# Decoder layer in fp32: a rotated order of products in the soft-MoE stage, its ending moved into the last chunk, and dispatch weights from one exponential

### Which function is being tuned?

```python
x = _layernorm(x + attn(x))                      # B=64, S=128, D=256, 16 heads
x = _layernorm(x + cross_attn(x, ctx_1024, mask))
# the stage that the diff touches; N=64 experts of P=32 slots, NP = N*P = 2048
logits   = einsum('bmd,dnp->bmnp', x, phi)
dispatch = softmax(logits, axis=0)               # over the 64 batches
combine  = softmax(logits.reshape(b, m, n*p), axis=-1)   # over the 2048 slots
slots    = einsum('bmd,bmnp->bnpd', x, dispatch)
y        = einsum('bnpd,nde->bnpe', slots, W) + bias
out      = einsum('bnpd,bmnp->bmd', y, combine)
x = _layernorm(x + out)
```

### Which lines change?

In TensorE's loop body the order of the six parts is rotated: the transposes of the combine weights and the logits now stand between the first slot sums and the second pair of experts, and the output product closes the step. The transposes lag one step more (T_LAG), in the step of their output product. ScalarE reads the logits in the middle of its body instead of at the end, and makes the combine exponentials in two halves around the second readings; VectorE takes the maxima in the same step, in the middle, and accumulates the output at the end of its body. GpSimd's multiplication by the reciprocal sum is gone: the dispatch weights are exp(logit - (maximum + ln(sum))), for which ScalarE takes one Ln per chunk. The running row maximum is held in two buffers without a copy. The ending works on quads of 4 batches, each in the steps after its last output product, so 15 of the 16 quads are treated while the products of the last chunk still run; the residual rows are loaded into freed slots of the logits' ring.

```diff
-        S_LAG, Y_LAG, C_LAG, O_LAG = D_LAG + 1, D_LAG + 2, D_LAG + 2, D_LAG + 3
+        S_LAG, Y_LAG, C_LAG, T_LAG, O_LAG = D_LAG + 1, D_LAG + 2, D_LAG + 2, D_LAG + 3, D_LAG + 3
+        RES_FREE = NALL - RINGQ + RES_SLOTS
+        ADD_AT, SQUARE_AT, VAR_AT, NORM_AT, STORE_AT = (NALL - NQ + O_LAG + n for n in (1, 1, 2, 3, 4))
+        T_LAST = NQ + STORE_AT
+        def final_at(t, offset):
+            return t - offset if 0 <= t - offset < NQ else None
...
 # TensorE
-                y, s, c, o, l = (quad_at(t, lag) for lag in (Y_LAG, S_LAG, C_LAG, O_LAG, 0))
+                y, s, c, o, l = (quad_at(t, lag) for lag in (Y_LAG, S_LAG, T_LAG, O_LAG, 0))
                 if y is not None:
                     expert_pair(y, 0)
                 if s is not None:
                     slot_sums(s, 0)
-                if o is not None:
-                    out_product(o)
+                if c is not None:
+                    turn_combine(c)
+                if l is not None:
+                    logits_of(l)
                 if y is not None:
                     expert_pair(y, 1)
                 if s is not None:
                     slot_sums(s, 1)
-                if l is not None:
-                    logits_of(l)
-                if c is not None:
-                    turn_combine(c)
+                if o is not None:
+                    out_product(o)
...
 # ScalarE, the new order of its body (waits left out)
+                y_hi(y, 0); slots_hi(s, 0)
+                (turned) f_cT[HI] <- b_cT          # was first
+                (d) f_d <- exp(f_d)                # was second
+                (e) f_e <- exp(f_e)
+                (l) logits <- b_logits             # was last, behind expert_hi and phi_hi
+                combine(c, 0)
+                (d) f_dp[HI] <- f_d
+                y_hi(y, 1); slots_hi(s, 1)
+                combine(c, 1)
+                if k is not None:
+                    squares_of(k)
...
+                n = chunk_at(t, SUM_AT)
+                if n is not None:
+                    act.wait_ge(sig["f_sum"], n + 1)
+                    if n:
+                        act.wait_ge(sig["f_shift"], n)
+                    nc.scalar.activation(f_log, f_sum, ACT.Ln).then_inc(sig["f_log"], 1)
...
 # VectorE
-                nc.vector.reciprocal(f_rsum[:, c % 2], f_sum).then_inc(sig["f_rsum"], 1)
+            def dispatch_shift(c):
+                dve.wait_ge(sig["f_log"], c + 1)
+                if c >= 2:
+                    dve.wait_ge(sig["f_d_shifted"], (c - 1) * NQ)
+                nc.vector.tensor_tensor(f_shift[:, c % 2], f_max[:, c % 2], f_log, ALU.add).then_inc(sig["f_shift"], 1)
...
+            for t in range(T_LAST):
+                l, before, e, s, y, turned, o = (quad_at(t, lag) for lag in (0, 1, E_LAG + 1, S_LAG, Y_LAG, T_LAG, O_LAG))
+                dispatch_shift(c); y_lo(y, 0); slots_lo(s, 0)
+                (turned) f_cT[LO] <- b_cT - f_cT[HI]
+                between(t, before, e)
+                row_scales(added); add_rows(added, 0)
+                maxima(l); row_maxima(l)
+                add_rows(added, 1); means_of(added)
+                y_lo(y, 1); slots_lo(s, 1)
+                normalise(normed, 0); variance_of(squared)
+                for j in range(Q4):
+                    accumulate(o, j)
+                normalise(normed, 1)
...
 # GpSimd
-                    pool.tensor_tensor(f_d, logits[:, d % RINGQ], over_quad(f_max[:, d // NQ % 2]), ALU.subtract).then_inc(sig["f_d_shifted"], 1)
+                    pool.tensor_tensor(f_d, logits[:, d % RINGQ], over_quad(f_shift[:, d // NQ % 2]), ALU.subtract).then_inc(sig["f_d_shifted"], 1)
...
-                if d is not None:
-                    pool.wait_ge(sig["f_d_exp"], d + 1)
-                    pool.wait_ge(sig["f_rsum"], d // NQ + 1)
-                    pool.tensor_tensor(f_d, f_d, over_quad(f_rsum[:, d // NQ % 2]), ALU.mult).then_inc(sig["f_dispatch"], 1)
```

More of the change, by code:

```diff
@@ L288, in decoder_layer @@
         f_factor = carve([GROUPS, P])
[L289 to L292, removed]
+        f_max, f_shift = carve([2, P]), carve([2, P])
+        f_sum, f_log = carve([P]), carve([P])
+        f_rowdiff = carve([B])
+        f_chunkmax, f_rowmax = carve([2, B]), carve([2, B])
         f_neg, f_keep = carve([2, B]), carve([2, B])
@@ L456, in _ @@
                     load_xt(l + 2)
[L458 to L468, removed]
+                k = final_at(t, ADD_AT - 2)
+                if k is not None:
+                    if k == 0:
+                        sp.wait_ge(sig["f_combine"], 2 * RES_FREE)
+                        sp.wait_ge(sig["f_d_shifted"], RES_FREE)
+                    if k >= RES:
+                        sp.wait_ge(sig["f_added"], Q4 * (k - RES + 1))
+                    load_rows(k)
+                k = final_at(t, STORE_AT)
+                if k is not None:
+                    sp.wait_ge(sig["f_normed"], Q4 * (k + 1))
+                    sp.dma_start(out[k * Q4:(k + 1) * Q4].rearrange("b s d -> s b d"), acc[:, k * Q4:(k + 1) * Q4, 0:D]).then_inc(sig["out_stored"], DMA)
+            sp.wait_ge(sig["out_stored"], DMA * NQ)
         @block.tensor
@@ L901, in combine @@
                     act.wait_ge(sig["f_cT_psum"], c)
-                for j in range(Q4):
+                for j in (2 * half, 2 * half + 1):
                     b = c % NQ * Q4 + j
@@ L919, in slots_hi, with squares_of @@
                                      b_slots[:, :].rearrange("p (b x n) -> p b x n", b=Q4, x=EC), COPY).then_inc(sig["f_slots_hi"], 1)
-            phi_hi(0)
-            for t in range(T_END):
-                l, e, d, s, y, c, turned = (quad_at(t, lag) for lag in (0, E_LAG, D_LAG, S_LAG, Y_LAG, C_LAG, C_LAG + 1))
+            def squares_of(k):
+                act.wait_ge(sig["f_negmean"], k + 1)
+                for j in range(Q4):
+                    if Q4 * k + j > 1:
+                        act.wait_ge(sig["f_squares"], Q4 * k + j - 1)
+                    nc.scalar.activation(norm_junk[:, j % 2], acc[:, Q4 * k + j, 0:D], ACT.Square, bias=n_negmean[:, k, j:j + 1],
+                                         accum_out=n_squares[:, k, j:j + 1]).then_inc(sig["f_squares"], 1)
+            phi_hi(0)
+            for t in range(T_LAST):
+                l, e, d, s, y, c, turned = (quad_at(t, lag) for lag in (0, E_LAG, D_LAG, S_LAG, Y_LAG, C_LAG, T_LAG))
+                if y is not None:
+                    y_hi(y, 0)
+                if s is not None:
+                    slots_hi(s, 0)
                 if turned is not None:
@@ L962, in _ @@
                     phi_hi(c)
[L963 to L976, removed]
         @block.vector
@@ L1325, in slots_lo, with row_scales @@
                                         f_slT[:, s % 2, HI, h].rearrange("p x b n -> p b x n"), ALU.subtract).then_inc(sig["f_slots_lo"], 1)
-            phi_lo(0)
[L1328 to L1331, removed]
+            def row_scales(k):
+                dve.wait_ge(sig["f_acc"], Q4 * (NALL - NQ + k + 1))
+                rows = slice(Q4 * k, Q4 * (k + 1))
+                if k == 0:
+                    dve.wait_ge(sig["f_combine"], 2 * RES_FREE)
+                    dve.wait_ge(sig["f_d_shifted"], RES_FREE)
+                nc.vector.reciprocal(n_rsum[:, k], acc[:, rows, D:DA].rearrange("p b o -> p (b o)")).then_inc(sig["f_n_rsum"], 1)
@@ new lines, in add_rows @@
+            def add_rows(k, half):
+                dve.wait_ge(sig["f_n_rsum"], k + 1)
+                dve.wait_ge(sig[f"f_res{k % RES}"], DMA * (k // RES + 1))
+                for j in (2 * half, 2 * half + 1):
+                    b = Q4 * k + j
+                    nc.vector.scalar_tensor_tensor(acc[:, b, 0:D], acc[:, b, 0:D], n_rsum[:, k, j:j + 1], res_ring[:, k % RES, j],
+                                                   ALU.mult, ALU.add, accum_out=n_total[:, k, j:j + 1]).then_inc(sig["f_added"], 1)
@@ new lines, in means_of, with variance_of, normalise @@
+            def means_of(k):
+                dve.wait_ge(sig["f_added"], Q4 * (k + 1))
+                nc.vector.tensor_scalar(n_negmean[:, k], n_total[:, k], -1.0 / D, None, ALU.mult).then_inc(sig["f_negmean"], 1)
+            def variance_of(k):
+                dve.wait_ge(sig["f_squares"], Q4 * (k + 1))
+                nc.vector.tensor_scalar(n_veps[:, k], n_squares[:, k], 1.0 / D, LN_EPS, ALU.mult, ALU.add).then_inc(sig["f_veps"], 1)
+            def normalise(k, half):
+                dve.wait_ge(sig["f_rstd"], k + 1)
+                for j in (2 * half, 2 * half + 1):
+                    b = Q4 * k + j
+                    nc.vector.tensor_scalar(acc[:, b, 0:D], acc[:, b, 0:D], n_negmean[:, k, j:j + 1], n_rstd[:, k, j:j + 1],
+                                            ALU.add, ALU.mult).then_inc(sig["f_normed"], 1)
@@ new lines, in _ @@
+            phi_lo(0)
+            for t in range(T_LAST):
```

(50 more changed lines are left out.)

79 lines of the change are left out of this document (38 added, 41 removed).

### What did one profiled run look like?

One profiled execution on the slowest core, in us unless ns is written; L12 is line 12 of the kernel. 1 busy time (PEld: TensorE's weight loads), 2 busy tenths in 40 slices (PEclk: granted clock), 3 DMA queues, 4 the chain that ended last, 5 costly groups with the idle time before them and its releaser, 6 DMA issues.

```text
span 4380.4 us, 152441 instructions
## 1 busy us (share of the span) xinstructions
PE 3814.0 (87%) x50434; PEld 3090.7 (71%) x50434; DVE 3463.9 (79%) x10770; ACT 3458.3 (79%) x11325; POOL 2522.3 (58%) x2126
## 2 busy tenths in 40 slices
PE   5888888888888888887489999999999999999982
PEld 3566666666666666664378888888888888888871
DVE  4777777777777777787478888888888888888866
ACT  4988888888888888897367777777777777777764
POOL 1344444444444444445477777777777777777741
PEclk9999999999999999998799999999999999999996
DMA  1222222222222222222444444444444444444324
GB/s 54 72 71 72 66 74 68 74 66 77 65 77 65 73 70 70 70 70 74 126 140 142 139 143 136 143 138 144 138 135 143 136 138 147 136 144 135 100 74 159
DMA packets 544477, 455.99 MB, mean 104 GB/s; under 512 B 45505, under 2 KB 535745, under 8 KB 544065
## 3 DMA queue, kind: packets, MB, share of 16 engines
q1 hardware_dynamic: 544064, 450.28, 33.4%
HBM read 391.38 MB, written 33.55 MB: 97 GB/s over the span
## 4 chain that ended last, share of the span: by engine, by line
PE 41%; ACT 19%; DVE 19%; issue 13%; POOL 3%; ACTq 2%; DVEq 1%; DMA 1%; SPq 1%; POOLq 0%
PE bank_score_b L678 10%; ACT arena L780 7%; PE bank_turn L705 6%; PE bank_score_a L691 5%; ACT arena L789 4%; PE bank_value L579 3%; DVE arena L1306 3%; PE bank_score_b L675 3%; PE bank_turn L490 2%; PE bank_score_s L523 2%; PE bank_score_s L730 2%; PE bank_turn L499 2%; PE bank_score_a L540 2%; DVE arena L1334 2%; ACT arena L968 2%
## 5 line engine op out<-in xcount | busy, mean ns | idle before, releaser
L678 PE MATMUL bank_score_b<-arena 128*128 128x256 f16 x6144 | 813.7, 273 | 0.0
L780 ACT ACTIVATE arena<-arena 128x128 f32<-128x128 f32 x2048 | 798.9, 409 | 1.5 <-DVE arena L1040 1.1
L1410 POOL TENSOR_TENSOR arena<-arena 128x512 f32<-128x512 f32 x256 | 266.3, 1040 | 801.1 <-DVE arena L1074 801.0
L678 PEld LDWEIGHTS bank_score_b<-arena 128*128 128x128 f16 x6144 | 601.7, 98 | 67.9
L1016 DVE TENSOR_TENSOR arena<-bank_turn,arena 128x256 f16<-128x256 f32 (+3 forms) x704 | 331.7, 493 | 218.9 <-ACT arena L768 218.3
L1306 DVE TENSOR_TENSOR arena<-bank_score_b,arena 128x512 f16<-128x512 f32 x512 | 352.0, 688 | 192.0 <-ACT arena L912 190.7
L912 ACT ACTIVATE arena<-bank_score_b 128x512 f16<-128x512 f32 x512 | 303.3, 592 | 244.5 <-PE bank_score_b L678 244.5
L768 ACT ACTIVATE arena<-bank_turn 128x256 f16<-128x256 f32 (+3 forms) x704 | 303.5, 444 | 219.0 <-PE bank_turn L490 120.8
L691 PE MATMUL bank_score_a<-arena 128*128 128x128 f16 x6144 | 428.8, 220 | 5.4 <-POOL arena L1483 3.0
L1476 POOL TENSOR_TENSOR arena<-arena 128x512 f32<-128x512 f32 x256 | 327.7, 1280 | 176.4 <-ACT arena L931 176.2
L705 PE MATMUL bank_turn<-arena 128*128 128x128 f16 x6144 | 391.3, 221 | 42.9 <-DVE arena L1218 26.6
(11 more groups left out here) (139 smaller groups left out, 11856.9 us busy)
## 6 DMA issues: line engine op xcount, KB each, us to landing
arena<-scratch_x2T SPq DMA_DIRECT2D x256, 512.0 KB, 4.7
arena<-scratch_x_parts SPq DMA_DIRECT2D x256, 512.0 KB, 3.9
arena<-in_mask_dram SPq DMA_DIRECT2D x256, 256.0 KB, 2.9
arena<-arena SPq DMA_DIRECT2D x1536, 16.0 KB, 1.8
arena<-in_x_dram SPq DMA_DIRECT2D x128, 128.0 KB, 2.7
arena<-in_w_ffn_dram SPq DMA_DIRECT2D x64, 256.0 KB, 4.2
arena<-in_ctx_dram SPq DMA_DIRECT2D x64, 128.0 KB, 2.6
scratch_x<-arena SPq DMA_DIRECT2D x64, 128.0 KB, 1.8
```

The lines of the kernel that those rows point to most:

```text
L678: last = mm(dst, f_slT[:, y % 2, a, k, x_].rearrange("p b s -> p (b s)"), f_w[:, slot, p, k, x_, :], start=False, stop=k == DT - 1 and i == 2)
L780: last = nc.scalar.activation(c_prob[:, r, :], c_prob[:, r, :], ACT.Exp, bias=c_negmax[:, r:r + 1], scale=-1.0, accum_out=one(c_sum[:, st. ...
```

### How long did it take before?

| what | before |
|---|---|
| time, median of 3 (range) | 4384.4 us (4381.76 to 4386.75) |
| the profiled execution: its time / its span | 4382.24 us / 4380.4 us |
| busy over the span: TensorE / VectorE / ScalarE / GpSimd | 87% / 79% / 79% / 58% |
| granted TensorE clock from 2400 us to the end of the products | 1.00 |
| TensorE instructions of one full step, by the program | 128 matmuls and transposes |
| the output product of one step (48 matmuls, L730), first start to the start of the next product, in the drain | 1.44 us (4210.80 to 4212.24) |
| one step in the drain (no logits), from a first experts' product to the same one a step later | 7.52 us (4208.50 to 4216.02) |
| GpSimd's multiplication of the dispatch weights (L1476) | 1.280 us, 256 times |
| last output product accumulated on VectorE, start | 4300.95 us |
| stores of the output issued from | 4338.19 us |

### What was expected?

TensorE was taken to bound the mixture stage, busy 193.58 of 200 us, followed by an 80 us ending without it. The sum was 4384 - 65 (ending) + 10 (give-back) - 37 (full steps) = 4292 us, range 4245 to 4340.

### Did it help?

The edit saved 1.3% of the run time.

The changed kernel takes 4328.13 us (median of 4 runs, 4325.09 to 4328.31) against 4383.08 us before (median of 4, 4378.79 to 4386.75): a ratio of 0.9869, 95% interval 0.9857 to 0.9882, 55 us less. The forecast was 4292 us with a range of 4245 to 4340; the time lies in it, on its slow side.

A forecast was written before the change was run, and what follows sets the result against it.

The forecast's parts named there:

- The removed multiplication: GpSimd's multiplication of the dispatch weights: claimed to lie off the path and be worth little by itself.
- The full steps: Mixture stage: rotation puts the step at 7.9 us instead of 8.06, over some 230 full steps minus 37 us.
- The 8.06: Mixture stage before the change: 3174 TensorE instructions are 24.8 steps of 128, so a step takes 8.06 us.
- The waits: TensorE in full steps: first pair's low parts ready for certain; second slot sums leave about 0.1 us wait a step.
- The overlapped steps: Last sixteen steps: VectorE comes to some 8 us where a drain step takes 7.5, giving back about 10 us.
- VectorE's own work: Last sixteen steps: eight more VectorE instructions and four squares with accumulators each, some 8 us of work.
- The way in which the kernel could have ended slower: ScalarE's and VectorE's chains meet late; 0.4 us more a step gives about 4430 us; slower by over 0.2%: 0.06.
- the term of the ending: After the products: 80 us ending shrinks to an estimated 15 us with only the last quad left, minus 65.

### Why was the prediction right in its range and wrong in its terms?

The measured time, 4328.1 against 4383.1 us, has three parts that the runs separate. The main cause is that, in the rotated order, GpSimd's multiplication of the dispatch weights is gone: with VectorE's reciprocal and this multiplication put back alone the kernel took 4378.9 us, 51 us more, and with the ending put back in both the difference was 4410.2 - 4357.9 = 52.3 us. The second is the ending inside the last chunk: with it alone put back behind the last product the kernel took 4357.9 us, so it is worth 30 us. Against both stands the rotated order: alone, it made the kernel slower, 4410.2 against 4385.7 us. Along this path +24.6 - 52.3 - 29.8 = -57.5 us, against -55 measured beside another set of runs of the kernel before. The order of the path matters: the logarithm in the old order of products was not run, so 51 us is what it is worth after the rotation, and part of it may be a loss that only the rotated order causes with the multiplication in place.

- The removed multiplication was to be off the path and worth little by itself. That is the step of the prediction that failed, and it hid the largest term, 51 us. It is true that GpSimd is idle for much of a step (busy for 121.96 of 200 us without the multiplication and 150.66 with it) and that most full steps are 7.98 us with and without the multiplication. But a GpSimd instruction that begins ahead of a VectorE instruction between SBUF and SBUF, other than a reduction, makes the latter wait: at each chunk's edge the row maximum took 1196 instead of 216 ns, its negation 1166 instead of 185, the factors 1658 instead of 685. In the changed kernel VectorE's factors begin 0.13 us ahead of GpSimd's instruction beside them and keep their 0.69 us, while GpSimd's takes 1.69 instead of 1.27. VectorE's lateness reaches TensorE. In 11 of the 13 chunks a fourth instruction, the difference of the row maxima, took 1.34 instead of 0.21 us; TensorE then stood for 2.9 instead of 1.9 us, and its granted clock fell to the lower level behind each of these stands. Such a chunk is 133.0 to 133.5 us, the two others 130.8 and 131.1. So about 18 of the 49 us in these chunks are the clock, 11 the fourth instruction. In the drain, ScalarE waits 0.8 us a step for the multiplication itself, and (with the ending put back too) a step is 7.88 instead of 6.98 us. The logarithm pays for this with two table loads of 1.28 us a chunk, which cost 12.9 us in the 13 chunks and 1.2 in the drain, by a kernel with a copy in place of the logarithm, and the balance is still 51 us.
- The full steps were to gain 37 us by the rotation, from 8.06 to 7.9 us a step. The 8.06, worked out from 128 instructions a step, was itself too low: the steps took 8.16 us in the mean, of which the ordinary ones were already 7.98. The rotation did not shorten these; after the change they are 7.98 too, and the mean is 8.08. The 13 chunks gained 18.3 us, in their few long steps, and that gain is not the rotation's: by itself it made these chunks longer, 1714.2 against 1698.1 us. The waits were foreseen rightly: the first low parts are ready (TensorE waited for them five times, 1.9 us in all), and the second slot sums with their two readings are not covered by the output product, which is now TensorE's wait in nearly all steps. Its size was not: 67.6 us in 234 waits is 0.29 us a step, not 0.1. What the sum left out is that the second readings stand behind eight other ScalarE instructions. With the first half of the combine exponentials moved behind them, undisturbed steps took 7.77 us and the kernel 4300.2 us.
- The ending was to save 65 us and saved 67.5 (80.6 to 13.1 us behind the start of the last accumulation). The mechanism and the size were right.
- The overlapped steps were to give back 10 us; they gave back 33 (last 31 steps, 254.7 us against 221.8 with the ending put back). VectorE's own work was sized well, at 8 us a step: with GpSimd's two dispatch instructions cut to one column the step took 7.95 us. It takes 9.30 because about two of VectorE's additions or normalisations a step wait for GpSimd (the longest addition 1498 ns, the median 481). With that work cut the last 31 steps took 19 us less, about 4 of them because the changed kernel's profiled run had three stretches at TensorE's lower clock there. The rest is that the comparison was with the old drain step of 7.53 us; the new one without the ending is 6.98.
- The start of the full steps, 11 us later in the profiled run after than before, had no term at all. It goes with the clock granted in the fill ahead of it, and not with the order: kernels with the same rotated order started between 2368.4 and 2379.1 us.

The way in which the kernel could have ended slower was named as ScalarE's and VectorE's chains meeting late in a step, at 4430 us if a step grew by 0.4 us. The rotation alone came near it (4410), though by long steps at the chunk's edge and not by every step.

That the time lies in the range is luck for the most part, since the errors cancelled: the rotation cost 25 us instead of giving 37, the give-back was three times as large, and an unforeseen 51 us stood on the other side. Only the term of the ending was right in mechanism and size.

### What carries over to other kernels?

An engine that is idle for a good part of the time is not free: before moving work onto GpSimd, or calling its work free, look for VectorE instructions between SBUF and SBUF that run in the same window, and compare the minimum, median and maximum duration of one line. A line whose maximum is 1 us above its minimum names the collision; but one that is hit every time shows nothing by itself (1191/1196/1205 ns), so compare it with the same instruction in another version of the kernel, or lay GpSimd's timeline beside it. Then look at how long TensorE stands in consequence: here a stand that grew from 1.9 to 2.9 us also cost it its clock, and the second loss (1.6 us) was larger than the first (1.0 us). When a pipeline's order is rotated, read the queue of each engine in order, since the second of two readings waits behind everything that stands before it. When an ending is moved under the last steps, size those steps by the engine that the ending loads, against the step that the new order will have there.

### What did the runs show of the hardware?

- VectorE and GpSimd: VectorE's SBUF-to-SBUF instructions of 216, 185 and 685 ns (median) became 1196, 1166 and 1658 ns with the multiplication of 1.28 us put back on GpSimd. VectorE's low parts and accumulations from PSUM were not stretched (0.69 and 0.48 us in both), nor its reductions from SBUF (0.68 and 1.05 us in both). The one that began clearly later waited: in the changed kernel VectorE's factors, 0.13 us ahead of GpSimd's instruction, took 0.69 us and GpSimd's 1.69 instead of 1.27. Where the two began within 0.02 us of each other, now the one waited and now the other: the same VectorE instruction took 0.21 us in 2 chunks and 1.34 us in 13.
- TensorE's clock after a stand: with the multiplication put back, the 12 stands of 2.9 us at the chunks' edges were each followed by the lower of the two levels, the two of 1.9 us were not; with the ending put back as well it was 6 stands of 2.9 us, each with a fall, and 8 of 1.9 us without. In the kernel before, two of 14 stands of 1.9 us were followed by a fall. One fall made the step behind it 9.62 instead of 7.98 us.
- Tables: one logarithm among exponentials makes two loads of 1283 ns each.
- The clock in the fill: from about 2130 us, where only logits are made, TensorE's granted clock stands at one of its two levels, and steps of 3.00 us (24 products in 1.50 us) stand beside steps of 4.22 us (the same 24 in 2.72 us). From 2140 to 2220 us the granted clock was 0.95 in the profiled run before and 0.80 in the one after. The changed kernel and the one with only the ending put back run the same fill; in the latter that window was at 0.90 and the full steps started at 2373.0 instead of 2378.9 us:

```profile
2140.00:2220.00 80.00, 42.19 (x522) 38.17 (x521) 42.82 (x60) 28.01 (x48) 46.39 (x37) 0.80 0.50 153
```

```profile
2140.00:2220.00 80.00, 38.90 (x546) 35.08 (x543) 44.27 (x63) 31.77 (x54) 49.57 (x40) 0.90 0.53 169
```

(first the changed kernel, then the one with the ending put back). The other runs extend this. By the mean granted clock from 2120 to 2250 us, the full steps started at 2368.4 us with 0.88 (the kernel with the copy), 2373.0 with 0.83 (the ending put back), 2379.1 with 0.77 (the exponentials moved) and 2378.9 with 0.78 (the changed kernel), all in the rotated order, and at 2367.8 with 0.87 in the kernel before. So most of the 11 us vary between executions and go with the clock, and differences of that size between two profiled runs should not be explained by the change. A small part is the logarithm's: the first chunk of accumulations was 127.9 us without it and 129.2 with it. No run holds the clock of the fill fixed.
